# The last 192 FFN rows as chunks of 128 and 64, with side-by-side products on TensorE

## The chip, the core and the metric

One Trainium2 chip, one of its cores. The metric is the device time of one launch in microseconds; a kernel's time is the median of its runs. The kernel before took 2387.53 us (three runs, 2386.7 to 2391.1).

## The reference

One transformer layer on x of shape (2, 1024, 1024): attention, then a feed-forward network (FFN) whose weights are 4-bit numbers with a scale and a zero for each group of 64 input columns.

```python
def dequantize(W_q, scale, zero):
    w = jnp.stack([W_q >> 4 & 15, W_q & 15], axis=-1).reshape(out, half * 2)
    w = (w.reshape(out, -1, 64) - zero[:, :, None]) * scale[:, :, None]
    return w.reshape(out, half * 2)

x = x + _layernorm(attention(_layernorm(x)))          # 32 heads, 8 key heads, causal, rope
n = _layernorm(x)                                     # 2048 tokens x 1024
g = jnp.einsum('bsh,ih->bsi', n, Wg)                  # Wg, Wu: 2752 x 1024
u = jnp.einsum('bsh,ih->bsi', n, Wu)
h = jax.nn.silu(g) * u
x = x + _layernorm(jnp.einsum('bsi,hi->bsh', h, Wd))  # Wd: 1024 x 2752
```

The change touches how the 2752 rows of Wg and Wu, and the 2752 columns of Wd, are cut into chunks.

## The kernel before, in words

The kernel has three phases: projections (`phase_project`), attention (`phase_attention`) and `phase_tail`, which holds the output projection, the FFN and the last normalisation. Each engine has its own program, and semaphores order them. Only `phase_tail` changes.

Numbers are kept as a sum of two float16 parts (high and low), and a product of two such numbers is three matmuls: high x high, high x low, low x high.

**Gate and up products.** The 2752 rows are cut into 22 chunks (`CHUNKS`): 20 of 128 rows and the last two of 96 (`LASTW`), `width(c)` tells which. The products of a chunk with the tokens go by a scheme of seven products (`N_PROD`, `product(e, j)` at L1252 to L1284) in place of eight: the 2048 tokens are two halves, each half is two token blocks of 512 (`TB`), and one evaluation e = (c, b) treats chunk c with token block b of both halves. There are `N_E` = 44 evaluations. Each product is 12 matmuls (four slices k of the input, three terms), so an evaluation is 84 matmuls into four banks of PSUM; evaluations with even and odd e use the one half of PSUM and the other. The factors made from the tokens, `K.X`, fill the tile `region`; product j reads the factor `FACTOR[j]`.

Beside the products, VectorE, ScalarE and GpSimd unpack the next chunk's weights (`unpack`, `shifted`, `scaled`, `combine`, `high`, `low`; lines L1544 to L1569, L1402, L1830) and combine the seven results into h (`keep_m2`, `keep_m1`, `part_u`, `part_v`, `part_w`, `gate1`, `gate2`, `gated1`, `up2`, `gated2`, then `high1`, `high2`, `low1`, `low2`). SyncE stores h to DRAM (`store(e)`, L1161 to L1168), high and low parts for both halves.

**Down products.** The down weights come as 11 groups g (`load_down(g)`, L1144 to L1159: a DMA of packed numbers, L1152, and four of scales and zeros, L1159). A group has the even rows of 256 in the upper four bits and the odd rows in the lower four, which makes two chunks. VectorE unpacks (`down_unpack`, L1619 and L1621), subtracts the zero (`down_shifted`, L1631), multiplies (`down_scaled`, L1636), ScalarE writes the high part (`down_high`, L1445) and VectorE the low part (`down_low`, L1642). Groups pass through a ring of four places (`D_RING`). The results `wd` lie in `region`, over the factors of the tokens, so `down_high` waits until evaluations have ended (L1444: e=42 for chunks under 14, e=43 for the others); ring places 2 and 3 lie there too and wait for the last evaluation.

`down(i, c)` (L1286 to L1309) multiplies token tile i (128 tokens, 16 tiles) with chunk c: three terms times two halves of 512 output columns, six matmuls, added into `D[i % 4]`, a quarter of PSUM. Tiles 0 to 3 run chunk by chunk while the weights are still being unpacked; tiles 4 to 15 each run all 22 chunks in a row. Their h rows are loaded from DRAM by `load_h(tb, place, signal)` (L1170 to L1175) for token block tb = i // 4 in four places of SBUF (`PLACES`), each place for a range of chunks. For token block 0 the ranges are 0 to 6, 7 to 8, 9 to 15 and 16 to 21; for block 1 they are 0 to 11, 12 to 15, 16 to 17 and 18 to 21.

**SyncE's queue** sets the order of all transfers, by hand. At the end of the gate and up products it is: `load_down(0)`, `store(40)`, `store(41)`, `load_down(1)`, then h of block 0 (places 0 and 1), `store(42)`, `load_down(2)` and `load_down(3)` (these wait for the end of all products), `store(43)`, h of block 0 (place 2, then place 3), `load_down(4)` to `load_down(10)`, then, once VectorE has scaled all chunks, two residual loads (L1179) and h of block 1 (place 3, then 0, 1 and 2, these when all of `wd` is ready). Tile 4's first matmul waits for the last of them.

`norm(i)`, `scale_rows(i)` and GpSimd's addition end each tile, and SyncE stores it.

Of the kernel before, what the change touches and what calls it, by code (L numbers as in the profile page):

```python
# [16 lines left out]
ALU = mybir.AluOpType  # L17
AX = mybir.AxisListType

P = 128  # L20
# [15 lines left out]
LASTW = (INTER - GROUPS * GROUP_I) // 2  # L36
# [965 lines left out]
H_SLOT = CHUNKS * 2 * TB  # L1002
N_E = 2 * CHUNKS
D_RING = 4


def phase_tail(nc, K, x, x1_dram, gu_q, gu_sz, down_q, down_sz, h_dram, out):
    with ExitStack() as ctx:
# [77 lines left out]
        wd = K.region[:, 0:CHUNKS * 2 * E].rearrange("p (c x n) -> p c x n", c=CHUNKS, x=2)  # L1086
# [21 lines left out]
        h_out = [sem(f"h_out{i}") for i in range(2)]  # L1108
        dq_in, dz_in = [sem(f"dq_in{i}") for i in range(D_RING)], [sem(f"dz_in{i}") for i in range(D_RING)]
# [8 lines left out]
        width = lambda c: LASTW if c >= 2 * GROUPS else P  # L1118
# [3 lines left out]
        def _(sp):  # L1122
# [4 lines left out]
            def load_chunk(c):  # L1127
                n, k = width(c), c % 2
                o = c // 2 * (4 * P) + k * 2 * n
# [14 lines left out]
            def load_down(g):  # L1144
                w, k = width(2 * g), g % D_RING
# [6 lines left out]
                sp.dma_start(dq[k][0:w, :], down_q[g * P:g * P + w, :]).then_inc(dq_in[k], 16)  # L1152
# [4 lines left out]
                for q in range(w // 32):  # L1157
                    src = down_sz[g * 4 + q:g * 4 + q + 1].rearrange("a x n -> (a x) n")
                    sp.dma_start(dsz[k][q * 32:(q + 1) * 32, :, :], src.partition_broadcast(32)).then_inc(dz_in[k], 16)  # L1159

            def store(e):  # L1161
                c, b = divmod(e, 2)
                w = width(c)
                sp.wait_ge(lo1_ok, e + 1)
                sp.wait_ge(lo2_ok, e + 1)
                for half in range(2):
                    n = half * T + b * TB
                    sp.dma_start(h_dram[c, 0:w, :, n:n + TB], hh[e % 2][half][0:w, :, :]).then_inc(h_out[e % 2], 16)  # L1168

            def load_h(tb, place, signal):  # L1170
                first, last, space = PLACES[tb % 2][place]
                for a, b, n in ((first, min(last, 2 * GROUPS), P), (max(first, 2 * GROUPS), last, LASTW)):
                    for x in range(2 if a < b else 0):
                        src = h_dram[a:b, 0:n, x, tb * TB:(tb + 1) * TB].rearrange("c p n -> p c n")
                        sp.dma_start(space[0:n, a - first:b - first, x, :], src).then_inc(signal, 16)  # L1175
# [16 lines left out]
            for c in range(CHUNKS - 1):  # L1192
# [4 lines left out]
                store(2 * c)  # L1197
                store(2 * c + 1)
            load_down(1)
# [796 lines left out]
```

## Time and profile before

| | before |
|---|---|
| median of three runs | 2387.53 us |
| the profiled execution's own time | 2386.41 us |
| its span (first to last instruction) | 2384.7 us |
| TensorE busy | 2291.1 us, 96% |
| VectorE busy | 1359.2 us, 57% |
| ScalarE busy | 854.6 us, 36% |
| GpSimd busy | 641.0 us, 27% |
| mean granted TensorE clock | 0.993 |

The span is 1.7 us shorter than the execution's own time, and that execution is 1.1 us under the median. Phases in the span: the FFN's gate and up products run from about 1106 to 1915 us, the down products from 1915 to 2376 us. In the profile's rows a line number names a line of the kernel, `out<-in` the tiles written and read, and a time in brackets is the idle time ahead of an instruction with what ended it. The duration of a single matmul in a row (about 380 ns) includes the pipeline's latency: the distance between two starts is the pace.

### The profile page before, as it was taken

What the parts mean: (1) busy time and instruction counts of PE and PEld (TensorE: products, weight loads), DVE (VectorE), ACT (ScalarE), POOL (GpSimd) and SP (SyncE); (2) the same over time, 40 slices, a digit from 0 to 9 for tenths busy, and PEclk for the clock granted to TensorE, in tenths of its full rate; (3) what the DMA queues carried; (4) which work ended last, traced back from release to release, by engine and by line L of the source; (5) the groups of instructions that cost most, each with busy time, mean ns of one, the idle gap of its engine ahead of it and who ended that gap; (6) DMA issues with size and microseconds to landing.
All of it is one profiled execution on the core that took longest, in us unless ns stands there. A gap on an engine that the chain in (4) does not pass through costs nothing.

```text
span 2384.7 us, 48136 instructions
## 1 busy us (share of the span) xinstructions
PE 2291.1 (96%) x20344; PEld 1268.2 (53%) x20437; DVE 1359.2 (57%) x2080; ACT 854.6 (36%) x1375; POOL 641.0 (27%) x491
## 2 busy tenths in 40 slices
PE   6899989999999999999999999999999999999998
PEld 4445557777777764444444444444444544444443
DVE  6644466667677643878766666666666678100100
ACT  3311136777777673334333333323333222000000
POOL 2533332223223221342433333323323200100010
PEclk9999989999999999999999999999999999999999
DMA  4323131221221202222333232232321486614110
GB/s 168 138 92 98 42 115 31 54 52 33 55 48 37 55 22 89 80 88 82 78 89 75 59 80 75 67 80 64 78 73 48 121 213 163 214 36 131 36 36 36
DMA packets 117863, 192.51 MB, mean 81 GB/s; under 512 B 15952, under 2 KB 83280, under 8 KB 114736
## 3 DMA queue, kind: packets, MB, share of 16 engines
q1 hardware_dynamic: 117648, 189.42, 28.2%
q8 instruction: 162, 2.65, 0.5%
q14 instruction: 53, 0.43, 0.1%
HBM read 138.81 MB, written 50.05 MB: 79 GB/s over the span
## 4 chain that ended last, share of the span: by engine, by line
PE 47%; DVE 2%; SPq 2%; DMA 1%; issue 1%; ACT 0%; DVEq 0%; ACTq 0%
PE d_ps L1281 32%; PE d_ps L1307 14%; SPq L1175 1%; DVE wos L1631 1%; DVE region L1642 1%; DMA d_zn<-in_down_sz 1%; DMA held<-h_rows 0%; SPq L1159 0%; DVE wos L1621 0%; DVE wos L1619 0%; DVE wos L1636 0%; SPq L1152 0%; DVE d_o_st L1649 0%; DVE region L1813 0%; ACT region L1457 0%
## 5 line engine op out<-in xcount | busy, mean ns | idle before, releaser
L168 DVE TENSOR_REDUCE mpart<-b_m 128x4 f32<-128x512 f32 x528 | 328.2, 684 | 166.1 <-PE b_m L155 166.0
L1281 PE MATMUL d_ps<-region,d_wc 128*128 128x512 f16 (+1 forms) x1848 | 403.0, 381 | 8.2 <-ACT wos L1408 6.5
L1281 PE MATMUL d_ps<-region,held 128*128 128x512 f16 (+1 forms) x1848 | 400.7, 379 | 0.0
L857 ACT ACTIVATE region<-b_st,k_score 128x512 f32<-128x512 f32 x576 | 349.6, 696 | 87.9 <-PE b_st L801 87.1
L1281 PEld LDWEIGHTS d_ps<-region,d_wc 128*128 128x128 f16 (+1 forms) x1848 | 185.1, 100 | 223.8 <-issue 12.2
L1281 PEld LDWEIGHTS d_ps<-region,held 128*128 128x128 f16 (+1 forms) x1848 | 184.9, 100 | 213.9
L820 PE MATMUL b_av<-region,held 128*32 128x128 f32 x4608 | 233.8, 275 | 0.0
L820 PE MATMUL b_av<-region,b_ones 128*32 128x128 f32 x4608 | 231.3, 273 | 0.0
L661 PE MATMUL a_pr<-region 128*128 128x512 f16 x960 | 217.8, 382 | 0.6 <-ACT held L563 0.6
L1649 DVE BATCH_NORM_STATS2 d_o_st<-d_ps 128x6 f32<-128x512 f32 x32 | 20.7, 689 | 318.7 <-PE d_ps L1307 318.7
L1307 PE MATMUL d_ps<-region,wos 128*128 128x512 f16 (+1 forms) x864 | 188.5, 379 | 1.9 <-DMA held<-h_rows 1.9
L963 POOL TENSOR_SCALAR_AFFINE_SELECT region<-region 128x512 f32<-128x512 f32 x128 | 80.5, 634 | 404.3 <-ACT region L857 404.3
L1320 PE MATMUL d_ps<-wos,region 128*128 128x512 f16 x768 | 172.0, 385 | 10.7 <-ACT d_x L1369 7.2
L801 PE MATMUL b_st<-early,kst 98*128 98x512 f16 x396 | 151.7, 388 | 8.7 <-ACT region L857 4.5
L1843 POOL TENSOR_TENSOR d_xin<-d_xin 128x512 f32<-128x512 f32 (+1 forms) x44 | 71.6, 1627 | 316.3 <-DVE d_xin L1598 316.3
L1830 POOL TENSOR_TENSOR d_x<-wos 128x512 f32<-128x512 f32 (+1 forms) x105 | 147.8, 1423 | 14.3 <-DVE held L1569 7.5
L661 PEld LDWEIGHTS a_pr<-region 128*128 128x128 f16 x960 | 92.2, 98 | 103.2 <-issue 3.0
L1872 POOL TENSOR_TENSOR region<-region 128x1024 f32<-128x1024 f32 x15 | 35.2, 2344 | 401.8 <-ACT region L1457 401.8
L155 PE MATMUL b_m<-kst,early 96*128 96x128 f16 x1392 | 136.9, 221 | 5.3 <-ACT mrow L193 2.4
L1307 PEld LDWEIGHTS d_ps<-region,wos 128*128 128x128 f16 (+1 forms) x864 | 84.3, 98 | 104.3 <-issue 2.4
L820 PEld LDWEIGHTS b_av<-region,b_ones 128*32 128x32 f32 x4608 | 137.9, 110 | 0.0
L820 PEld LDWEIGHTS b_av<-region,held 128*32 128x32 f32 x4608 | 130.2, 110 | 11.3 <-issue 2.2
(214 smaller groups left out, 2966.3 us busy)
## 6 DMA issues: line engine op xcount, KB each, us to landing
early<-q_rows SPq DMA_DIRECT2D x48, 256.0 KB, 4.5
wos<-in_gu_sz SPq DMA_DIRECT2D x40, 256.0 KB, 6.6
h_rows<-d_xin SPq DMA_DIRECT2D x40, 256.0 KB, 2.6
h_rows<-d_x SPq DMA_DIRECT2D x40, 256.0 KB, 3.0
d_zn<-in_gu_sz SPq DMA_DIRECT2D x36, 256.0 KB, 6.8
early<-in_x SPq DMA_DIRECT2D x16, 512.0 KB, 6.1
q_rows<-wos SPq DMA_DIRECT2D x64, 128.0 KB
d_xin<-in_x SPq DMA_DIRECT2D x16, 512.0 KB, 4.2
```

The lines of the kernel that those rows point to most:

```text
L155: last = nc.tensor.matmul(bank[:, h * P:(h + 1) * P], K.qst[u % 3][0:96, h, l * P:(l + 1) * P], K.kst[u % 3][0:96, kt * P:(kt + 1) * P], s ...
L168: nc.vector.tensor_reduce(K.mpart[:, :, l, s - base(l)], bank.rearrange("p (h c) -> p h c", h=GQ), AX.X, ALU.max)\
L661: last = nc.tensor.matmul(PR[k % 2][half][:], whl[j + 1][:, a, c, half * P:(half + 1) * P], K.xT[:, b, c, t * TB:(t + 1) * TB], start=(c = ...
L801: nc.tensor.matmul(ST[G % ST_RING][:], K.kst[u % 3][0:98, kt * P:(kt + 1) * P], K.qst[u % 3][0:98, :, l * P:(l + 1) * P], start=True, stop ...
L820: last = nc.tensor.matmul(AV[bank % 2][h * DH:(h + 1) * DH, x, l % 2, :], lhs, p32[:, G % RING, h * P:(h + 1) * P], start=(first and x == ...
L857: nc.scalar.activation(p32[:, G % RING, :], ST[G % ST_RING][:], ACT.Exp, scale=K.k_score[:, place_of(u)[1] // 2:place_of(u)[1] // 2 + 1]). ...
L963: nc.gpsimd.affine_select(out=d, in_=d, compare_op=ALU.is_ge, fill=0.0, base=0, pattern=[[0, GQ], [1, P]], channel_multiplier=-1).then_inc ...
L1281: last = nc.tensor.matmul(bank(e, j)[0:w, :], wc[c % 2][:, j, a, k, 0:w], K.X[:, 4 * b:4 * b + 4, FACTOR[j], x, k, :], start=(j in OPENS a ...
L1307: last = nc.tensor.matmul(D[i % 4][:, h * 512:(h + 1) * 512], h_at(i // 4, c)[0:w, a, cols], wd[0:w, c, b, h * 512:(h + 1) * 512], start=( ...
L1320: last = nc.tensor.matmul(Y[i % 2][:, h * 512:(h + 1) * 512], K.ctxT[:, i // 2, i % 2, a, c, :], K.wohl[:, c, b, h * 512:(h + 1) * 512], s ...
L1830: nc.gpsimd.tensor_tensor(wsum_of(c)[:, q % 2, 0:n], wf_of(c)[:, a, 0:n], wf_of(c)[:, b, 0:n], op).then_inc(w_sum, 1)
L1843: nc.gpsimd.tensor_tensor(t[0:n, :], t[0:n, :], g2[0:n, :], ALU.mult).then_inc(h2_ok, 1)
```

## The change

The last 192 rows become a chunk of 128 (chunk 20) and one of 64 (chunk 21). There are still 22 chunks, but 43 evaluations: e=40 and e=41 are chunk 20 with the two token blocks, and e=42 is chunk 21 with both token blocks at once. There each matmul has 64 columns of weights, and the two blocks' matmuls alternate, writing PSUM partitions 0 to 63 and 64 to 127 of the same bank. The work on the results (VectorE, ScalarE, GpSimd) then treats 128 partitions, whose halves belong to different token blocks.

In the down projection of chunk 21, h's 64 rows are loaded twice, into partitions 0 to 63 and 64 to 127; the weights of the first term pair are laid out as high part on partitions 0 to 63 and low part on 64 to 127, so that the terms high x high and high x low are one product of 128 rows. The third term (low part of h) uses 64 rows: partitions 0 to 63 for the first half of the output columns, 64 to 127 for the second. Six matmuls become four.

The packed rows of the last two chunks come as groups 10 and 11 (two loads of 64 rows, four of 32 rows), and `down_unpack` then takes two and four instructions. The chunks of `wd` are placed in `region` in the order in which e=42 frees the factors (`D_SLOTS`, `freed_by`). SyncE's order changes: `load_down(1)` goes ahead of `store(41)`, the last store is `store(42)` with four transfers, it comes behind h of block 0, place 2, and place 3 waits for it. Tiles 2 and 3 go ahead of tiles 0 and 1 in the first chunks of the down products. The unpacking of down chunks 0 to 3 is spread over e=41 and e=42 in place of e=42 and e=43.

```diff
-LASTW = (INTER - GROUPS * GROUP_I) // 2
-N_E = 2 * CHUNKS
+HW = P // 2
+N_E = 2 * CHUNKS - 1
+D_SLOTS = sorted(range(2 * CHUNKS), key=lambda s: (FACTOR.index(s % N_PROD), s // N_PROD))
+def freed_by(c):
+    return N_PROD * (N_E - 1) + 1 + FACTOR.index(D_SLOTS[2 * c + 1] % N_PROD)
+def packed_of(c):
+    return c // 2 if c < 2 * GROUPS else c - GROUPS
...
-        width = lambda c: LASTW if c >= 2 * GROUPS else P
+        width = lambda c: HW if c == CHUNKS - 1 else P
...
             def store(e):
...
+                    if e < N_E - 1:
+                        n = half * T + b * TB
+                        sp.dma_start(h_dram[c, :, :, n:n + TB], hh[e % 2][half][:, :, :]).then_inc(h_out[e % 2], 16)
+                    else:
+                        for b in range(2):
+                            n = half * T + b * TB
+                            sp.dma_start(h_dram[c, 0:HW, :, n:n + TB], hh[e % 2][half][b * HW:(b + 1) * HW, :, :])\
+                                .then_inc(h_out[e % 2], 16)
...
                 store(2 * c)
+                if c + 2 == CHUNKS:
+                    load_down(1)
                 store(2 * c + 1)
-            load_down(1)
...
-            store(2 * CHUNKS - 2)
             load_down(2)
             load_down(3)
-            store(2 * CHUNKS - 1)
-            sp.wait_ge(mm, N_PROD * N_E)
             sp.wait_ge(h_out[0], 32 * PLACES[0][2][1])
             load_h(0, 2, h_in[2])
+            store(N_E - 1)
             sp.wait_ge(h1_ok, N_E)
-            sp.wait_ge(h_out[0], 32 * PLACES[0][3][1])
+            sp.wait_ge(h_out[0], H_OUT[0])
             load_h(0, 3, h_in[3])
-            for g in range(4, GROUPS + 1):
+            for g in range(4, GROUPS + 2):
                 load_down(g)
...
+                blocks = ((0, 0), (HW, 1)) if e == N_E - 1 else ((0, b),)
...
                 for k in range(NC // 2):
                     for a, x in ((0, 0), (0, 1), (1, 0)):
-                        last = nc.tensor.matmul(bank(e, j)[0:w, :], wc[c % 2][:, j, a, k, 0:w],
-                                                K.X[:, 4 * b:4 * b + 4, FACTOR[j], x, k, :],
...
+                        for p, b in blocks:
+                            last = nc.tensor.matmul(bank(e, j)[p:p + w, :], wc[c % 2][:, j, a, k, 0:w],
+                                                    K.X[:, 4 * b:4 * b + 4, FACTOR[j], x, k, :],
...
+                else:
+
                     for h in range(2):
-                        last = nc.tensor.matmul(D[i % 4][:, h * 512:(h + 1) * 512], h_at(i // 4, c)[0:w, a, cols],
...
+                        nc.tensor.matmul(out[h], h_at(i // 4, c)[:, 0, cols], wd[c][0][:, h * 512:(h + 1) * 512],
+                                         start=False, stop=False)
+                    for h in range(2):
+                        last = nc.tensor.matmul(out[h], h_at(i // 4, c)[h * HW:(h + 1) * HW, 1, cols],
+                                                wd[c][1][h * HW:(h + 1) * HW, h * 512:(h + 1) * 512], start=False, stop=True)
...
-                    for i in (2 * pair, 2 * pair + 1):
+                    for i in (2 - 2 * pair, 3 - 2 * pair):
...
             def down_high(c):
-                n = width(c)
                 act.wait_ge(d_mul, c + 1)
-                act.wait_ge(mm, N_PROD * (N_E - 1 if c < 14 else N_E))
...
+                act.wait_ge(mm, freed_by(c))
+                last = c == CHUNKS - 1
+                ins = nc.scalar.activation(wd[c][last], dwf[:, c % 2, :], ACT.Copy, scale=K.sc[:, SD:SD + 1])
+                if last:
+                    ins = nc.scalar.activation(wd[c][0][0:HW, :], dwf[0:HW, c % 2, :], ACT.Copy, scale=K.sc[0:HW, SD:SD + 1])
...
+                n = P if g < GROUPS else HW if g == GROUPS else 32
+                for i, p in enumerate(range(0, P, n)):
+                    if (c if g < GROUPS else i) % 2 == 0:
+                        ins = nc.vector.tensor_scalar(dnib[p:p + n, :], dq[k][p:p + n, :], 4, 15, ALU.logical_shift_right,
+                                                      ALU.bitwise_and)
```

## Rows read from the trace of the kernel before

**Rows 1.** The page: busy times (part 1) and the chain by line (part 4).
```profile
PE 2291.1 (96%) x20344; PEld 1268.2 (53%) x20437; DVE 1359.2 (57%) x2080; ACT 854.6 (36%) x1375; POOL 641.0 (27%) x491
...
PE d_ps L1281 32%; PE d_ps L1307 14%; SPq L1175 1%; DVE wos L1631 1%; DVE region L1642 1%; DMA d_zn<-in_down_sz 1%; DMA held<-h_rows 0%; SPq L1159 0%; DVE wos L1621 0%; DVE wos L1619 0%; DVE wos L1636 0%; SPq L1152 0%; DVE d_o_st L1649 0%; DVE region L1813 0%; ACT region L1457 0%
```

**Rows 2.** Timeline of TensorE: start, us, instruction, count [idle before, ended by].
```profile
1022.40 6.89 PE L1320 MATMUL d_ps<-wos,region 128*128 128x512 f16 x24 [5.46 <-ACT d_x L1369]
...
1878.82 36.42 PE L1281 MATMUL d_ps<-region,held 128*96 128x512 f16 x168
1915.08 31.24 PE L1307 MATMUL d_ps<-region,d_wc 128*128 128x512 f16 x144
...
1954.44 10.54 PE L1307 MATMUL d_ps<-region,d_x 128*128 128x512 f16 x48 [2.05 <-DVE region L1642]
...
2034.24 15.70 PE L1307 MATMUL d_ps<-region,wos 128*128 128x512 f16 x72 [1.91 <-DMA held<-h_rows]
...
2370.98 5.35 PE L1307 MATMUL d_ps<-region,d_xin 128*128 128x512 f16 x24
```

**Rows 3.** Timeline of SyncE's queue (DMA issues) from store(41) to the residual loads.
```profile
1883.05 1.20 SPq L1168 DMA_DIRECT2D h_rows<-d_x  x2
...
1915.28 0.36 SPq L1152 DMA_DIRECT2D region<-in_down_q  x1
...
1920.40 1.21 SPq L1168 DMA_DIRECT2D h_rows<-d_x  x2
...
1934.78 0.59 SPq L1152 DMA_DIRECT2D held<-in_down_q  x1
...
2010.34 0.82 SPq L1179 DMA_DIRECT2D region<-x_rows  x2
```

**Rows 4.** Timeline of VectorE, and ScalarE's last down_high.
```profile
1918.80 1.27 DVE L1642 SCALAR_TENSOR_TENSOR region<-wos,sc,region 128x1024 f16<-128x1024 f32 x1
...
1950.10 1.23 DVE L1631 TENSOR_TENSOR wos<-wos,d_zn 128x1024 f32<-128x1024 int32 x1 [3.13 <-DMA d_zn<-in_down_sz]
...
2005.82 0.68 DVE L1621 TENSOR_SCALAR wos<-region 96x1024 int32<-96x1024 int32 x1
...
2007.83 1.22 DVE L1631 TENSOR_TENSOR wos<-wos,region 96x1024 f32<-96x1024 int32 x1
...
2010.23 2.58 DVE L1642 SCALAR_TENSOR_TENSOR region<-wos,sc,region 96x1024 f16<-96x1024 f32 x2
...
2010.34 1.15 ACT L1445 ACTIVATE region<-wos,sc 96x1024 f16<-96x1024 f32 x1 [3.26 <-DVE wos L1636]
```

**Rows 5.** The chain that ended last, 1700 to 2100: start, us, what.
```profile
1936.81 13.21 DMA d_zn<-in_down_sz
...
2026.83 7.28 DMA held<-h_rows
```

**Rows 6.** Timeline of TensorE in attention: around one run of 32-column matmuls.
```profile
902.30 0.39 PE L801 MATMUL b_st<-early,kst 98*128 98x512 f16 x1 [0.19 <-ACT region L857]
902.62 0.43 PE L820 MATMUL b_av<-region,held 128*32 128x128 f32 x8
...
905.05 0.40 PE L820 MATMUL b_av<-region,b_ones 128*32 128x128 f32 x8
905.38 0.39 PE L801 MATMUL b_st<-early,kst 98*128 98x512 f16 x1
```

**Rows 7.** Windows: stretch, us, busy of PE, PEld, DVE, ACT, POOL; PEclk, DMA share, GB/s.
```profile
1022.20:1025.40 3.20, 3.00 (x8) 1.08 (x9) 3.17 (x3) 1.61 (x2) 1.69 (x1) 0.50 0.00 0
...
1929.50:1939.50 10.00, 10.00 (x48) 4.50 (x47) 9.63 (x10) 2.30 (x2) 0.00 (x0) 1.00 1.09 345
...
1894.00:1900.00 6.00, 6.00 (x30) 3.41 (x29) 2.71 (x4) 1.75 (x3) 1.64 (x1) 1.00 1.04 329
```

**Rows 8.** DMA issues, 1840 to 2050: count, KB each, median us to landing.
```profile
h_rows<-d_xin SPq DMA_DIRECT2D x4, 192.0 KB, 2.7
```

**Rows 9.** Groups of weight loads by form, 1700 to 2380: count | busy, mean ns | idle.
```profile
L1307 PEld LDWEIGHTS d_ps<-region,wos 128*128 128x128 f16 x768 | 75.0, 98 | 92.9 <-issue 2.4
```

More of the change, by code:

```diff
@@ L1151, in load_down @@
                     sp.wait_ge(d_nib, 2 * (g - D_RING + 1))
-                sp.dma_start(dq[k][0:w, :], down_q[g * P:g * P + w, :]).then_inc(dq_in[k], 16)
+                rows, n, at = (P, P, g * P) if g < GROUPS else ((HW, HW, g * P) if g == GROUPS else (32, 32, GROUPS * P + HW))
+                for p in range(0, P, n):
+                    sp.dma_start(dq[k][p:p + n, :], down_q[at:at + rows, :]).then_inc(dq_in[k], 16)
                 if g < 2:
@@ L1156, in load_down @@
                     sp.wait_ge(d_mul, 2 * (g - D_RING + 1))
-                for q in range(w // 32):
-                    src = down_sz[g * 4 + q:g * 4 + q + 1].rearrange("a x n -> (a x) n")
+                for q in range(4):
+                    row = g * 4 + q if g < GROUPS else 4 * GROUPS + (q % 2 if g == GROUPS else 2)
+                    src = down_sz[row:row + 1].rearrange("a x n -> (a x) n")
                     sp.dma_start(dsz[k][q * 32:(q + 1) * 32, :, :], src.partition_broadcast(32)).then_inc(dz_in[k], 16)
@@ L1645, in norm @@
+                ins.then_inc(d_lo, 1)
             def norm(i):
@@ L1739, in _ @@
                 first = b == 0 and c + 1 < CHUNKS
-                second = b == 1 and c + 1 < CHUNKS
+                second = b == 1
+                ahead = e == N_E - 2
                 if first:
@@ L1762, in _ @@
                     low(c + 1, 3)
-                elif b == 0:
-                    down_unpack(1)
-                    down_scaled(0)
-                else:
+                    if ahead:
+                        down_unpack(0)
+                else:
+                    down_low(0)
+                    down_unpack(2)
                     down_shifted(2)
-                    down_scaled(2)
                 part_w(e, 0)
@@ L1787, in _ @@
                     low(c + 1, 5)
-                elif b == 0:
-                    down_unpack(2)
+                    if ahead:
+                        down_shifted(0)
+                else:
+                    down_unpack(3)
+                    down_shifted(3)
                 part_w(e, 2)
@@ L1792, in _ @@
                     scaled(c + 1, 3)
+                elif ahead:
+                    down_scaled(0)
+                elif not second:
+                    down_scaled(3)
                 gated1(e)
@@ L1796, in _ @@
                 up2(e)
+                if ahead:
+                    down_unpack(1)
                 low1(e)
@@ L1953, in chunked @@
 def chunked():
-    starts = range(0, INTER, GROUP_I)
-    return [np.arange(s + c, min(s + GROUP_I, INTER), 2) for s in starts for c in range(2)]
+    full = GROUPS * GROUP_I
+    last = [np.concatenate([np.arange(a + c, b, 2) for c in range(2)]) for a, b in ((full, full + P), (full + P, INTER))]
+    return [np.arange(s + c, s + GROUP_I, 2) for s in range(0, full, GROUP_I) for c in range(2)] + last
 def kernel(**inputs):
```

145 lines of the change are left out of this document (65 added, 80 removed).

## The prediction

> **What bounds the kernel now.** I read the page first: TensorE is busy for 96% of the span, and two of its lines, L1281 (the gate and up products) and L1307 (the down products), are 46% of the chain that ended last [rows 1]. Then I read the timeline of TensorE around the place of the change. The reader should see that the up products run without a gap: each evaluation e (one 128-wide or 96-wide chunk against one token block) is 84 matmuls of 512 columns, and the 168 matmuls of e=42 and e=43 last from 1878.82 to 1915.08, 36.26 us, that is 0.216 us each and 18.13 us for an evaluation, for 96 columns of weights as for 128. The down products start at 1915.08 (I call the end of the up products T; before, T=1915.2) and run at the same 0.216 us, with two waits of note, 2.05 and 1.91 us [rows 2].
>
> The second wait is the telling one. Token tiles i=0 to 3 are worked through beside the unpacking of the down weights, and tile 4 waits for h rows. The chain view runs from T not through TensorE but through other queues: SyncE's issues, a transfer of down scales that lands at 1950.1, then VectorE without a pause (one chunk per 4.44 us: the subtractions at 1950.10 and 2007.83 are 13 chunks apart), then the h loads that land at 2034.1 [rows 3 to 5]. So TensorE has only 1.9 us less work than this side chain. Whatever TensorE is spared between T and 2034 can't come out, and whatever lengthens the side chain goes into the time.
>
> **Up products.** 336 matmuls of 96 columns (4 evaluations) become 168 of 128 columns (e=40, 41) and 168 of 64 columns in e=42. Before, 72.5 us; e=40 and 41 are still 36.26 us. If the two token blocks run side by side, e=42 is 84 pairs, 18.13 us; if not, 168 turns, 36.3 us. The trace shows side-by-side products in attention: matmuls of 32 weight columns to four groups of PSUM partitions. Eleven rows of eight lie between 902.62 and 905.05, so eight take 0.221 us and one 28 ns, while its 128 moving columns need 54 ns alone at the pace of 512 in 0.216 [rows 2, 6]. I take 84 x 0.216 = 18.13 us. A price for a change of tile shape comes from the same rows: from a 98x128 matmul to the first 32-wide one 0.32 us instead of 0.216, back 0.33 instead of 0.22, so 0.10 and 0.11 us. **T moves by -18.13 + 0.1 = -18.0 us.** The Trainium skill (TensorEngine Tiling (Array Packing), Key Properties) says that a change of tiling mode drains TensorE but gives no price; the rows give the 0.1 us.
>
> **Is everything ready 18 us sooner?** Loads of h for chunks 0 to 8 are issued behind store(41), about 1884 [rows 3], and no longer share the queue with the second down load, which now goes out an evaluation earlier. They are 2.3 MB; at 329 GB/s [rows 7] that is 7 us, done near 1893, before the new T of 1897. VectorE now prepares down chunks 0 to 3 in e=41 and e=42. In e=42 I count 7 steps of the gate (0.6 to 0.75 us) and 11 of the down weights (0.6 to 1.28), some 16 us of 18.1; down_low(2) then ends at about T+6.2 instead of T+4.9 [rows 4]. TensorE wants chunk 2 at T+5.2 (24 matmuls at 0.216), so it waits about 1 us, which lies beside the side chain and costs nothing. Pair order 2,3 before 0,1 only follows the parity of the last evaluation.
>
> **The h store in SyncE's queue.** After T, SyncE issues down groups 2 and 3, the h load of place 2, store(42), the h load of place 3 and then group 4, whose scales open VectorE's long run. Before, the token blocks of one parity were stored an evaluation earlier, so place 3 waited for nothing and the queue never ran empty from 1915.28 to the issue of group 4 at 1934.78 [rows 3]. Now store(42) holds both blocks, and place 3 must wait until it has landed, behind all that was queued; group 4 is queued behind that wait. A store on an empty queue took 2.7 us to land [rows 8], little of it data (0.4 MB at 345 GB/s is 1.1 us) [rows 7]. I take 2.2 us of empty queue, and 0.26 MB more (the store is 0.52 MB instead of 0.39, place 3 1.57 instead of 1.44): 0.8 us. **Together +3.0 us; bounds 1 and 6** (the gap hidden, or twice paid, at the landing and the fresh start).
>
> **VectorE's run.** Chunk 20 is unpacked by two instructions of 64 partitions and chunk 21 by four of 32, instead of one each. An unpack costs 0.6 us beside its neighbours, whatever its partitions (96 here) [rows 4]: 4 more are +2.4 us. The high part of chunk 21 is two ScalarE instructions; down_low(20) covers one of them (1.28 us against 1.15, [rows 4]), the second shows: +1.1 us. SyncE meanwhile issues 6 h loads instead of 4 between the residual loads at 2010.34 and place 0, about 1 us that lies beside that 1.1, and the loads hold 0.13 MB more: +0.4. **Together +3.9 us** (bounds 3 and 5). One more down group (1.5 MB) is loaded while VectorE is the slower side; hidden.
>
> **The wait ahead of tile 4.** The rows land at 2034.1 - 18.0 + 3.0 + 3.9 = 2023.0. TensorE is free at 2032.3 - 18.0 - 1.7 (four short last chunks, below) + about 3 (the waits for chunks 6 and 7 grow with group 4) = 2015.6. It idles 7.4 us instead of 1.9. After an idle time of 5.46 us at 1022 the granted clock was 0.50 (the 1.2 GHz level) for 1022.2 to 1025.4, and 24 matmuls took 6.89 us instead of 5.35 [rows 2, 7]: **+1.55 us**, bounds 0 and 1.6. The skill (TensorE: Matmul & The Clock Gate, Part 1) says that the clock halves after idleness and needs sustained work to return, which agrees.
>
> **Down products.** In chunk 21 six matmuls become two of 128 rows and two of 64 rows in different halves of the array. No row of before shows 64-row products. Side by side, one chunk is 3 turns plus two changes of shape: 0.65 + 0.21 = 0.86 us instead of 1.30, -0.43. In series 1.08, -0.22; with no price for the change of shape -0.65. I take -0.43, nearest to the attention rows. Only tiles 4 to 15 count: **12 x 0.43 = -5.2 us** (bounds -2.6 and -7.8). For tiles 0 to 3 it only lengthens the wait.
>
> **Sum.** -18.0 + 3.0 + 3.9 + 1.55 - 5.2 = -14.7 us. The profiled execution took 2386.4 us, span 2384.7; it becomes 2371.7. The median of the three runs lies 1.1 us above it: **2372.8 us**. Best terms together (-18 + 1 + 3 + 0 - 7.8) give 2365.7, worst (-18 + 6 + 5 + 1.6 - 2.6) 2379.5.
>
> **Rivals.** (A) Slower: the products do not run side by side in these shapes, neither the 64-column pairs nor the 64-row pairs. T stays (+0.2), the side chain still costs 3.0 + 3.9 and 1.55, and the down products give 2.6: +6.1 us, 2393.6. The point is the pace in e=42: at 168 turns of 0.216 the change is a loss, at 84 a gain, and it breaks even where a pair takes about 0.39 us. Against it stand the attention rows; for it, that none of those is 64 wide. 5%.
> (B) The weight loads of a pair aren't hidden. A weight load takes 98 ns at 128 columns [rows 9]; 168 of them bare are 16.5 us, so +1.8 us and 2389.3. In attention each 28 ns step has a load of its own, which speaks against it. The skill (TensorE: Matmul & The Clock Gate, Part 3) says that a weight load overlaps running matmuls "only when row_grp differs", and a pair by columns shares its rows; that rule would lead here, the attention rows do not follow it. 5%.
> (C) The side chain does not bind: transfers catch up, and all of TensorE's savings come out, -18.0 - 16 x 0.43 = -24.9 us, 2362.6. It needs VectorE's run to start 9 us sooner than I see. 9%.
> (D) The store wait costs far more than 6 us, because its landing and the restart of a loaded queue are slower than on an empty one; at 9 us the time is 2378.8, at 12 us 2381.8. 11%.
> My forecast has 70%.
>
> **Chances.** A measurement of this kernel can tell about 0.2%, 4.8 us. The forecast, C and nearly all of D are faster: 0.89. B and the rest of D within: 0.06. A slower: 0.05. The range 2364 to 2381 holds the forecast's bounds and most of D, and leaves out C, A and B, just under 2 in 10.
>
> **What would show it.** In the trace of after: e=42 with 168 matmuls in 18.2 us (36 in rival A, 25 to 35 in B); VectorE's first wait for group 4's scales at T+38 instead of T+34.9; four unpacks of 32 partitions; TensorE idle 6 to 9 us ahead of tile 4 and the granted clock at 0.50 behind it; one tile of down products in 28.1 us instead of 28.5. If TensorE idles 2 us or less there, the side chain was misjudged (C). If a tile takes 28.3 us, the 64-row pairs run in series.

## The result and the profile after

| | before | after |
|---|---|---|
| median | 2387.11 us (2386.39 to 2391.1, 4 runs) | 2373.91 us (2370.48 to 2374.37, 4 runs) |
| ratio, 95% interval | | 0.9938, 0.9925 to 0.9950 |
| the profiled execution, its span | 2386.41, 2384.7 us | 2373.75, 2372.0 us |
| TensorE busy | 2291.1 us | 2271.4 us |

The changed kernel is 13.2 us faster; 14.7 us were forecast (2372.8 us). TensorE's work fell by some 25 us at the full clock: 18.0 in the up products and 16 times 0.43 in the down products. It is busy for only 19.7 us less, because two stretches of it ran at the lower clock (2.9 and 2.1 us more, in the rows at 1934.46 and 2024.88 below). So about 12 us of what it was spared did not come out.

The timeline of TensorE in the changed kernel (start, us, instruction, count, idle time before it), which answers to [rows 2]:

```profile
1878.66 18.32 PE L1309 MATMUL d_ps<-region,held 128*64 128x512 f16 x168
1896.91 5.35 PE L1336 MATMUL d_ps<-region,d_wc 128*128 128x512 f16 x24
1903.16 26.07 PE L1336 MATMUL d_ps<-region,d_wc 128*128 128x512 f16 x120 [0.89 <-DVE region L1676]
1934.46 8.25 PE L1336 MATMUL d_ps<-region,d_wc 128*128 128x512 f16 x24 [5.23 <-DVE region L1676]
...
2024.88 17.77 PE L1336 MATMUL d_ps<-region,wos 128*128 128x512 f16 x72 [5.34 <-DMA held<-h_rows]
...
2054.14 0.59 PE L1341 MATMUL d_ps<-region,d_xin 128*128 128x512 f16 x2
2054.67 0.39 PE L1344 MATMUL d_ps<-region,d_xin 64*128 64x512 f16 x2
2054.99 5.35 PE L1336 MATMUL d_ps<-region,wos 128*128 128x512 f16 x24
```

The first two rows are the gain in the up products: 168 matmuls of 64 columns start at 1878.66 and are followed 18.25 us later, where 168 of 96 columns took 36.26. The last three are the new chunk 21 of a tile: from 2054.14 to 2054.99, 0.85 us where six matmuls took 1.30. The row at 2024.88 is the price: TensorE idles 5.34 us ahead of tile 4 (1.91 before), and its next 72 matmuls take 17.77 us instead of 15.70. The row at 1934.46 shows the same a stage earlier, at chunk 6: after 5.23 us of idle time, 24 matmuls take 8.25 us instead of 5.35, with the granted clock at 0.50 from 1934.5 to 1940. That stretch lies beside the side chain, so it only shortens the wait ahead of tile 4.

The timeline of SyncE's queue, for [rows 3]: the store of e=42 and what stands behind it.

```profile
1897.02 0.35 SPq L1169 DMA_DIRECT2D region<-in_down_q  x1
...
1902.16 1.03 SPq L1199 DMA_DIRECT2D held<-h_rows  x2
1903.30 11.13 SPq L1190 DMA_DIRECT2D h_rows<-d_xin  x4
1920.17 0.36 SPq L1199 DMA_DIRECT2D wos<-h_rows  x1
...
1923.65 0.58 SPq L1169 DMA_DIRECT2D held<-in_down_q  x1
...
2000.80 0.82 SPq L1206 DMA_DIRECT2D region<-x_rows  x2
```

Here T is the start of the first down matmul, 1896.91 (1915.08 before; the prediction's T=1915.2 is 0.1 us off). The store's issue is held up by the full queue (11.13 us), and SyncE then stands still until 1920.17, T+23.3. Group 4 goes out at T+26.7; before, it went out at T+19.7. The windows between (us, busy of TensorE, weight loads, VectorE, ScalarE, GpSimd, then granted clock, DMA share, GB/s) show the queue running dry, and last the clock behind tile 4's wait:

```profile
1916.00:1918.00 2.00, 2.00 (x11) 0.88 (x10) 1.97 (x2) 0.00 (x0) 0.00 (x0) 1.00 1.09 356
1918.00:1920.00 2.00, 2.00 (x11) 0.88 (x9) 2.00 (x3) 1.15 (x1) 0.00 (x0) 1.00 0.44 148
1920.00:1922.00 2.00, 2.00 (x11) 0.94 (x10) 1.83 (x3) 0.00 (x0) 0.00 (x0) 1.00 0.32 44
...
2025.00:2028.40 3.40, 3.40 (x9) 1.18 (x8) 0.90 (x3) 1.30 (x2) 1.02 (x1) 0.50 0.72 293
```

The timeline of VectorE, for [rows 4]: its waits for group 4, the unpacks of chunk 21, and the last low part.

```profile
1901.82 1.28 DVE L1676 SCALAR_TENSOR_TENSOR region<-wos,sc,region 128x1024 f16<-128x1024 f32 x1
...
1932.52 0.69 DVE L1650 TENSOR_SCALAR wos<-held 128x1024 int32<-128x1024 int32 x1 [9.90 <-DMA held<-in_down_q]
...
1937.85 1.23 DVE L1666 TENSOR_TENSOR wos<-wos,d_zn 128x1024 f32<-128x1024 int32 x1 [3.44 <-DMA d_zn<-in_down_sz]
...
1994.07 0.67 DVE L1650 TENSOR_SCALAR wos<-region 32x1024 int32<-32x1024 int32 x1
...
1996.15 0.69 DVE L1653 TENSOR_SCALAR wos<-region 32x1024 int32<-32x1024 int32 x1
...
2003.03 1.28 DVE L1679 SCALAR_TENSOR_TENSOR region<-wos,sc,region 64x1024 f16<-64x1024 f32 x1 [1.06 <-ACT region L1476]
```

Before, the two waits for group 4 were 4.51 and 3.13 us, and the scales landed at T+35.0. Now they land at T+40.9. Unpacking 32 partitions takes 0.67 to 0.69 us, as 96 or 128 do.

### The profile page after: what moved, and what is told of

Read it like the earlier page. It is cut to its first block, busy times and chain, and to the rows that moved or that the text cites. A ratio compares the mean times of both kernels' runs of the same rounds, so it can differ in the third digit from the quotient of the medians.

```text
span 2372.0 us, 48066 instructions
## 1 busy us (share of the span) xinstructions
PE 2271.4 (96%) x20312; PEld 1248.7 (53%) x20405; DVE 1356.7 (57%) x2076; ACT 854.0 (36%) x1370; POOL 637.9 (27%) x489
## 4 chain that ended last, share of the span: by engine, by line
PE 46%; DVE 2%; SPq 2%; DMA 1%; issue 1%; ACT 0%; DVEq 0%; ACTq 0%
PE d_ps L1309 32%; PE d_ps L1336 14%; DVE wos L1666 1%; DVE region L1676 1%; SPq L1199 1%; DMA d_zn<-in_down_sz 1%; SPq L1190 0%; DMA held<-h_rows 0%; DMA h_rows<-d_xin 0%; DVE wos L1653 0%; DVE wos L1650 0%; PE d_ps L1341 0%; SPq L1177 0%; SPq L1201 0%; PE d_ps L1344 0%
## 5 line engine op out<-in xcount | busy, mean ns | idle before, releaser
L1309 PE MATMUL d_ps<-region,d_wc 128*128 128x512 f16 x1848 | 403.3, 380 | 8.3 <-ACT wos L1442 6.6
L1309 PE MATMUL d_ps<-region,held 128*128 128x512 f16 (+1 forms) x1848 | 382.6, 379 | 0.0
L1309 PEld LDWEIGHTS d_ps<-region,d_wc 128*128 128x128 f16 x1848 | 181.0, 98 | 228.2 <-issue 12.8
L1309 PEld LDWEIGHTS d_ps<-region,held 128*128 128x128 f16 (+1 forms) x1848 | 173.8, 99 | 207.0 <-issue 0.4
L1336 PE MATMUL d_ps<-region,wos 128*128 128x512 f16 x816 | 180.9, 382 | 5.3 <-DMA held<-h_rows 5.3
L1882 POOL TENSOR_TENSOR d_xin<-d_xin 128x512 f32<-128x512 f32 x43 | 69.9, 1626 | 309.0 <-DVE d_xin L1627 309.0
L1336 PEld LDWEIGHTS d_ps<-region,wos 128*128 128x128 f16 x816 | 79.3, 98 | 103.3 <-issue 10.7
## 6 DMA issues: line engine op xcount, KB each, us to landing
q_rows<-wos SPq DMA_DIRECT2D x64, 128.0 KB
```

The costliest lines, as they stand in the source:

```text
L1309: last = nc.tensor.matmul(bank(e, j)[p:p + w, :], wc[c % 2][:, j, a, k, 0:w], K.X[:, 4 * b:4 * b + 4, FACTOR[j], x, k, :], start=(j in OPE ...
L1336: nc.tensor.matmul(out[h], h_at(i // 4, c)[:, a, cols], wd[c][b][:, h * 512:(h + 1) * 512], start=(c == 0 and a == b), stop=False)
L1882: nc.gpsimd.tensor_tensor(t[:], t[:], g2[:], ALU.mult).then_inc(h2_ok, 1)
```

## The experiments

A few waits upstream of the change differ by up to 2.6 us from run to run (e=40 began between 1842.31 and 1844.93), so the traces are compared from T. The medians are each compared with the kernel before on the same chip.

| kernel | T | group 4's scales | tile 4 | idle ahead of it | end of span | ratio to before |
|---|---|---|---|---|---|---|
| before | 1915.08 | T+35.0 | T+119.2 | 1.91 | T+469.6 | 1 |
| changed | 1896.91 | T+40.9 | T+128.0 | 5.34 | T+475.1 | 0.9938 (0.9925 to 0.9950) |
| e8, changed again | 1899.53 | T+40.6 | T+127.1 | 4.80 | T+474.7 | 0.9927 (0.9910 to 0.9943) |
| e1, blocks apart | 1904.27 | T+41.2 | T+127.3 | 4.42 | T+474.1 | 0.9962 (0.9948 to 0.9976) |
| e5, same columns | 1915.96 | T+38.8 | T+125.6 | 5.11 | T+473.1 | 1.0007 (0.9998 to 1.0017) |
| e6, same rows | 1898.39 | T+38.8 | T+124.9 | 3.18 | T+472.5 | 0.9936 (0.9922 to 0.9951) |
| e7, one unpack | 1897.70 | T+43.0 | T+126.8 | 3.37 | T+472.8 | 0.9916 (0.9901 to 0.9931) |
| e2, store first | 1897.35 | T+37.2 | T+124.1 | 5.19 | T+471.3 | 0.9911 (0.9896 to 0.9926) |
| e3, group 4 early | 1898.54 | no wait | T+118.8 | 1.38 | T+463.9 | 0.9897 (0.9882 to 0.9912) |
| e4, before with group 4 early | 1917.45 | no wait | no wait | 0 | T+464.5 | 0.9973 (0.9962 to 0.9983) |
| e9, group 4 third | 1899.37 | no wait | T+118.5 | 4.63 | T+465.0 | 0.9901 (0.9878 to 0.9923) |
| e10, third and one unpack | 1899.54 | no wait | T+114.6 | 1.30 | T+460.7 | 0.9886 (0.9866 to 0.9905) |
| e11, third and low part early | 1897.21 | no wait | T+120.1 | 4.66 | T+467.5 | 0.9901 (0.9884 to 0.9917) |

### e1: the two blocks one after the other

```diff
-                for k in range(NC // 2):
-                    for a, x in ((0, 0), (0, 1), (1, 0)):
-                        for p, b in blocks:
+                for (p, b), k in [(pb, k) for pb in blocks for k in range(NC // 2)]:
+                    for a, x in ((0, 0), (0, 1), (1, 0)):
+                        for _ in range(1):
```

> The changed kernel, but in e=42 each product runs its 12 matmuls of token block 0 and then its 12 of token block 1, in place of taking turns. Theory 1 (the gain of the up products is that the two blocks' matmuls run side by side): e=42 takes 168 turns of 0.216 us, 36.3 us instead of 18.25, everything behind it moves by 18.0 us, and the time is 2373.9 + 18.0 = 2392, over the kernel before. Rival (the shorter e=42 comes from something else, such as 64 columns being cheaper by themselves): e=42 well under 36 us, down to 18.3, and the time between 2374 and 2385.

Measured: 2380.16 us, and neither theory's number. The timeline of TensorE, and two windows at the start of e=42, of the instructions on the tile of PSUM alone (the count of matmuls is in the first brackets):

```profile
1878.72 25.61 PE L1309 MATMUL d_ps<-region,held 128*64 128x512 f16 x168
1904.27 31.38 PE L1336 MATMUL d_ps<-region,d_wc 128*128 128x512 f16 x144
```

```profile
1878.70:1880.40 1.70, 1.70 (x9) 0.91 (x9) 1.33 (x2) 0.00 (x0) 1.00 0.00 0
...
1880.40:1881.48 1.08, 1.08 (x11) 0.64 (x9) 0.00 (x0) 0.00 (x0) 1.00 0.06 15
```

e=42 took 25.55 us, not 36.3. The windows show why: after eight matmuls alone, eleven start in 1.08 us, twice the pace (the nine of the first window take in the last one of e=41). In the single starts, the ninth matmul begins at 1880.475 and another at 1880.481, and the next three turns are pairs too, 30 ns apart; then four start alone, and the pattern comes back with each run of twelve, about eight turns each. In one column group a matmul takes a turn of 0.216 us (e5, below), so the two of a pair go to different columns: the first four of one block's run start beside the last four of the other block's run, ahead of matmuls that stand before them in the program. A mark in the trace agrees: of a product's 24 matmuls only the last one raises a semaphore, and in the first product that one is the 27th to start, at 1882.879: three of the next product started before it. 14 runs that overlap by four are 116 turns, 25.1 us at 0.216. Putting the blocks apart does not keep them apart; a cleaner control was needed.

### e5: both blocks in the same columns

```diff
-                            last = nc.tensor.matmul(bank(e, j)[p:p + w, :], wc[c % 2][:, j, a, k, 0:w],
+                            last = nc.tensor.matmul(bank(e, j)[0:w, :], wc[c % 2][:, j, a, k, 0:w],
```

> The changed kernel, but in e=42 both token blocks write PSUM partitions 0 to 63, so their matmuls go to the same columns of the array; everything else, order and count too, is as in the changed kernel. Left out: the result of the second block of the last 64 rows. The run with the blocks apart took 25.6 us for e=42, not 36.3. Theory 1a (two column groups run beside each other even when their matmuls stand 12 apart in the queue, and one column group takes one matmul per 0.216 us): here e=42 takes 168 turns, 36.3 us, tile 4 comes 18 us later, 2392. Rival (a 64-column matmul is cheaper by itself, and side by side isn't needed): about 18 to 26 us, 2374 to 2381.

Measured: 2391.62 us against 2389.94 for the kernel before. The timeline of TensorE:

```profile
1879.58 36.45 PE L1309 MATMUL d_ps<-region,held 128*64 128x512 f16 x168
1915.96 31.39 PE L1336 MATMUL d_ps<-region,d_wc 128*128 128x512 f16 x144
```

The same 168 matmuls in the same order take 36.38 us, and the whole gain of the kernel is gone. So a 64-column matmul is no cheaper than one of 128, and the two column groups side by side are what halves e=42. The columns of the array and the partitions of PSUM change together in this edit; which of the two forbids the pairs, no run separates.

### e6: both 64-row matmuls in the same rows

```diff
-                        last = nc.tensor.matmul(out[h], h_at(i // 4, c)[h * HW:(h + 1) * HW, 1, cols],
-                                                wd[c][1][h * HW:(h + 1) * HW, h * 512:(h + 1) * 512], start=False, stop=True)
+                        last = nc.tensor.matmul(out[h], h_at(i // 4, c)[0:HW, 1, cols],
+                                                wd[c][1][0:HW, h * 512:(h + 1) * 512], start=False, stop=True)
```

> The changed kernel, but the two 64-row matmuls of chunk 21 both use partitions 0 to 63, so they can't run beside each other. Theory 4 (they run side by side in the changed kernel, for a half of the array each): a tile takes 0.21 us more, 28.28 instead of 28.07, and the stretch from tile 4 to the end 12 x 0.21 = 2.6 us more, about 2376.5; nothing changes ahead of tile 4, since the side chain hides it. Rival (they are in series already, or the change of shape is what costs): no difference.

Measured: 2374.98 us; the ratio can't be told from that of e8. The trace can tell it, as the distance between tiles. Timeline of TensorE, start of tile 5 and of tile 6 in this kernel, then in e8 (whose last row is cut off by the end of the window):

```profile
2051.00 0.60 PE L1344 MATMUL d_ps<-region,d_xin 64*128 64x512 f16 x2
2051.53 15.71 PE L1336 MATMUL d_ps<-region,wos 128*128 128x512 f16 x72
...
2079.80 15.71 PE L1336 MATMUL d_ps<-region,wos 128*128 128x512 f16 x72
```

```profile
2057.14 15.71 PE L1336 MATMUL d_ps<-region,wos 128*128 128x512 f16 x72
...
2085.20 15.07 PE L1336 MATMUL d_ps<-region,wos 128*128 128x512 f16 x69
```

A tile takes 28.27 us here and 28.06 in e8: 0.21 us, one turn. So the two 64-row matmuls do run side by side in the changed kernel. In its trace they start 4 ns apart, 0.31 us after the matmul before them and 0.32 ahead of the next, where 0.216 is the pace: 0.20 us for the two changes of shape.

### e2: the store ahead of place 2

```diff
+            store(N_E - 1)
             sp.wait_ge(h_out[0], 32 * PLACES[0][2][1])
             load_h(0, 2, h_in[2])
-            store(N_E - 1)
             sp.wait_ge(h1_ok, N_E)
```

> The changed kernel with one edit in SyncE's queue: store(42) ahead of the h load of place 2, as the last store was before. Theory 2 (group 4 lands late because SyncE waits for a store that is last in a full queue): the store lands while place 2 is still being loaded, the wait is over about T+16, group 4 is issued at T+19 to T+21 instead of T+26.6, VectorE's run starts 5 to 6 us sooner, TensorE's idle time ahead of tile 4 stays near 5 us since its own waits for chunks 6 and 7 shrink as well, and the time falls by about 5 us to 2369. Rival (the 0.26 MB more and the transfers' own rates make group 4 late): 2373 to 2374.

Measured: 2369.09 us, theory 2's number, though VectorE's run started 3.7 us sooner and not 5 to 6. SyncE's queue and VectorE's wait:

```profile
1902.45 2.65 SPq L1190 DMA_DIRECT2D h_rows<-d_xin  x4
1905.14 1.20 SPq L1199 DMA_DIRECT2D held<-h_rows  x2
1914.96 0.36 SPq L1199 DMA_DIRECT2D wos<-h_rows  x1
...
1919.09 0.58 SPq L1169 DMA_DIRECT2D held<-in_down_q  x1
```

```profile
1934.56 1.22 DVE L1666 TENSOR_TENSOR wos<-wos,d_zn 128x1024 f32<-128x1024 int32 x1 [3.28 <-DMA d_zn<-in_down_sz]
```

The wait ends at T+17.6 instead of T+23.3, group 4 goes out at T+21.7 instead of T+26.7, its scales land at T+37.2 instead of T+40.9, and tile 4 comes 3.9 us sooner from T. These are single executions, and the order of the changed kernel was traced in six (changed, e8, e1, e5, e6, e7): group 4 goes out between T+25.1 and T+28.8, and its scales land between T+38.8 and T+43.0. e2 lies ahead of all six in both, by 1.6 to 5.8 us in the scales.

The DMA engines show what went away. Their busy share, read in windows of 1 us from T+10 to T+32 and added up as what is missing to 1.05, falls short by 0.8 us in the kernel before, 3.8 in the changed kernel, 3.4 to 5.4 in the other five of its order, and 0.6 in e2. So with the store first the queue no longer runs dry, which is worth 3.2 us here. The scales still come 2.2 us later than before, with no empty stretch.

### e3 and e4: group 4 before the end of the up products

```diff
+            load_down(4)
             load_down(2)
             load_down(3)
+            store(N_E - 1)
             sp.wait_ge(h_out[0], 32 * PLACES[0][2][1])
             load_h(0, 2, h_in[2])
-            store(N_E - 1)
+            load_down(5)
             sp.wait_ge(h1_ok, N_E)
             sp.wait_ge(h_out[0], H_OUT[0])
             load_h(0, 3, h_in[3])
-            for g in range(4, GROUPS + 2):
+            for g in range(6, GROUPS + 2):
                 load_down(g)
```

e4 does the same in the kernel before (group 4 ahead of group 2, group 5 ahead of place 3).

> The changed kernel with down group 4 loaded before the end of the up products (its ring place is free once chunks 0 and 1 are scaled), store(42) ahead of place 2, and group 5 ahead of the wait for that store. Theory 3 (between T and tile 4 the side chain sets the time, and its slack is VectorE's two waits for group 4, 9.90 and 3.44 us): VectorE's run has no wait for group 4, the h rows of block 1 land 13 us sooner, about 2012, TensorE gets to tile 4 at about 2013.5 and is now the bound, the clock doesn't drop behind it (1.9 us back), and the time is about 2361. Rival (TensorE is held back elsewhere, or h loads of block 0 come too late because group 4 and 5 went ahead of them): 2366 or more.

> The kernel before with the same idea: group 4 loaded ahead of groups 2 and 3, group 5 ahead of place 3. Theory 3: there TensorE had only its waits of 0.70, 2.05 and 1.91 us to give back, 4.7 us, so 2382.5; the side chain has come to bind only in the changed kernel. Rival (the early load is worth the same in either kernel): 2374.

Measured: 2365.74 us for e3 and 2383.36 for e4, both against 2389.78. In e4 the waits of TensorE behind T are all gone; from T to the end it takes 464.5 us instead of 469.6, 5.1 us. In e3 it is 463.9 instead of 475.1, 11.2 us. The medians say that e3 is 24.0 us below the kernel before; theory 3's 2361 is 26.1 below it on the first chip, the rival's 2366 21.1, so e3 lies between the two. Nor are e3 and e4 quite the same edit: e3 also puts the store ahead of place 2, which alone gave 3.8 us from T to the end (e2). Without it some 7.4 us are left, still more than 5.1. The early load is worth more in the changed kernel, where the side chain is what sets the time up to tile 4. VectorE's waits in e3 show what is missing:

```profile
1909.01 0.69 DVE L1652 TENSOR_SCALAR wos<-region 128x1024 int32<-128x1024 int32 x1 [4.29 <-DMA region<-in_down_q]
1913.24 1.23 DVE L1668 TENSOR_TENSOR wos<-wos,region 128x1024 f32<-128x1024 int32 x1 [3.53 <-DMA region<-in_down_sz]
```

Group 2, needed first, now lands behind group 4, at T+14.7 instead of T+10.0.

### e9, e10, e11: group 4 behind group 3

```diff
             load_down(2)
             load_down(3)
+            load_down(4)
+            store(N_E - 1)
             sp.wait_ge(h_out[0], 32 * PLACES[0][2][1])
             load_h(0, 2, h_in[2])
-            store(N_E - 1)
+            load_down(5)
...
-            for g in range(4, GROUPS + 2):
+            for g in range(6, GROUPS + 2):
                 load_down(g)
```

> The changed kernel with the order of SyncE's queue after the up products: groups 2, 3 and 4, store(42), h of place 2, group 5, then the wait for the store and place 3. In the run with group 4 ahead of T, the scales of group 2 landed at T+14.7 instead of T+9.9, behind group 4 and the h loads. Theory 3a (that delay was the price of going too early): here VectorE's run begins at T+9.9 and has no wait for group 4, tile 4 is reached at about T+114 instead of T+128 (changed kernel) and T+118.8 (group 4 ahead of T), with no idle time over 3 us and no drop of the clock; from T to the end of the span about 460 us instead of 475, and a time of about 2359. Rival (a transfer bound: the bytes between T and T+45 are the same, so some group or h load comes late whatever the order): 464 us from T or more, 2363 and over.

Measured: 2364.28 us, with runs from 2360.97 to 2372.43. Theory 3a falls. VectorE's run does begin at T+9.2, but its waits are now for groups 5 and 6:

```profile
1908.61 1.23 DVE L1668 TENSOR_TENSOR wos<-wos,region 128x1024 f32<-128x1024 int32 x1 [2.45 <-DMA region<-in_down_sz]
1936.26 1.23 DVE L1668 TENSOR_TENSOR wos<-wos 128x1024 f32<-128x1024 int32 x1 [1.28 <-DMA wos<-in_down_sz]
1945.07 0.69 DVE L1652 TENSOR_SCALAR wos<-region 128x1024 int32<-128x1024 int32 x1 [1.90 <-DMA region<-in_down_q]
1949.25 1.23 DVE L1668 TENSOR_TENSOR wos<-wos,region 128x1024 f32<-128x1024 int32 x1 [2.29 <-DMA region<-in_down_sz]
```

Tile 4 comes at T+118.5, as in e3 (T+118.8). In these two orders the choice is only which group is late.

e10 adds one unpack for each of the last two chunks (the edit of e7, below).

> The kernel with group 4 third, and one unpack instruction each for chunks 20 and 21. Left out: the right nibbles for half of the last 192 rows of the down weights. In the changed kernel the same four instructions were worth about 2.7 us. Theory 3 (with group 4 third the side chain is about level with TensorE): they are worth the part of it by which tile 4 still waits for h, 0 to 1.5 us. Rival (VectorE's instructions cost their time wherever they stand): again 2.7 us.

Measured: 2360.70 us. Tile 4 in e9, then in e10:

```profile
2017.91 17.13 PE L1338 MATMUL d_ps<-region,wos 128*128 128x512 f16 x72 [4.63 <-DMA held<-h_rows]
```

```profile
2014.18 15.70 PE L1338 MATMUL d_ps<-region,wos 128*128 128x512 f16 x72 [1.30 <-DMA held<-h_rows]
```

In e10 it starts at T+114.6, 3.9 us sooner than in e9, and its idle time is 1.30 instead of 4.63. From VectorE's last wait for a group (group 6's scales) to the residual loads it is 42.26 us instead of 45.29: the four instructions took 3.0 of the 3.9 us, and the other 0.9 are transfers that landed sooner in this execution. The side chain still binds here, so the four instructions are worth all that they take; the expectation of 0 to 1.5 rested on theory 3a and fell with it. The medians (3.6 us apart) agree, though their intervals overlap.

e11 moves `down_low(2)` ahead of `up2(42)`.

> The kernel with group 4 third, and down_low(2) ahead of up2(42) in VectorE's order instead of behind low2(42). It is aimed at the 0.9 us that TensorE waits for chunk 2 in the changed kernel. Theory (TensorE is the bound now): that wait is gone and the time falls by up to 0.9 us. Rival (the side chain binds, or the results of e=42 come late for tiles 0 and 1): no gain, or a wait of like size at the first matmul of tile 0.

Measured: 2365.82 us. The wait for chunk 2 is gone, and tile 4 waits all the same:

```profile
1897.21 36.43 PE L1338 MATMUL d_ps<-region,d_wc 128*128 128x512 f16 x168
...
2017.31 17.96 PE L1338 MATMUL d_ps<-region,wos 128*128 128x512 f16 x72 [4.66 <-DMA held<-h_rows]
```

So the rival held: tile 4 still starts when the h rows land, and not when TensorE gets there. A wait of 0.9 us that lies beside the side chain costs nothing. The time alone could not show this: 0.9 us is less than the width of the intervals, and tile 4 even came 1.6 us later than in e9, since group 6's scales landed at T+51.4 instead of T+49.9.

### e7: one unpack instruction each, in the changed kernel

```diff
-                n = P if g < GROUPS else HW if g == GROUPS else 32
+                n = P
                 for i, p in enumerate(range(0, P, n)):
```

> The changed kernel with one unpack instruction each for chunks 20 and 21 in place of two and four. Left out: the right nibbles for half of their rows, so the last 192 rows of the down weights are wrong. Theory 3 (VectorE's run is on the path that sets the time, though VectorE is busy for 57% of the span): four instructions less, the run is 2.7 us shorter, tile 4 comes 2.7 us sooner, TensorE idles 2.6 us there instead of 5.3, and if the granted clock then stays at 1.00 another 1.7 to 2.1 us come back: 2371.2 down to 2369. Rival (VectorE has slack): 2373.9, as the changed kernel.

Measured: 2371.10 us, a ratio of 0.9916 against 0.9927 for e8, which is 2.6 us (3.2 by the medians), and the intervals alone do not settle it. In the trace VectorE's run, from its first step with group 4's scales to SyncE's residual loads, is 59.92 us (1940.73 to 2000.65) against 62.95 in e8 (1940.11 to 2003.06), 3.0 us less. Group 4 happened to land 2.4 us later in this execution, so tile 4 comes only 0.3 us sooner from T; but the clock stays up behind its idle time of 3.37 us. e10 against e9 is the clearer pair.

### e8: the changed kernel once more

> The changed kernel itself, on the same chip as the three beside it, so that their differences aren't those of chips. All theories: a ratio to the kernel before of 0.9925 to 0.995, and from the end of the up products to the end of the span 475 us.

Measured: 2374.29 us, 0.9927, T+474.7: as in the first measurement of the changed kernel, on the chip of e5 to e7.

## Why the prediction was right, and where its terms were off

The sum against the two profiled executions, each term in us:

| term | forecast | measured |
|---|---|---|
| end of the up products, T | -18.0 | -18.2 (1896.91 against 1915.08) |
| the store in SyncE's queue, T to group 4's scales | +3.0 (1 to 6) | +5.9 (40.9 against 35.0) |
| VectorE's run and the h loads, scales to tile 4 | +3.9 (3 to 5) | +2.9 (87.0 against 84.1) |
| the clock behind tile 4's wait | +1.55 (0 to 1.6) | +2.1 (17.77 against 15.70) |
| down products of tiles 4 to 15 | -5.2 | -5.4 (the rest of T to the end) |
| sum | -14.7 | -12.7 (2372.0 against 2384.7) |

**The up products** went as forecast, by the attention rows: the pairs take the pace of a single matmul. e5 shows that rival A was a real one: with only the up products in series the time is 2391.6 us; 2393.6 was worked out with the down products in series too. Rival B, bare weight loads, did not happen: 168 loads of 64 columns passed in 18.25 us. The Trainium skill (TensorE: Matmul & The Clock Gate, Part 3) says that a weight load overlaps running matmuls only when the row group differs; here the row group was the same and only the columns differed, and the trace does not agree.

**The side chain** did bind, and rival C did not happen. e3 and e4 show it from both sides, e10 and e11 by what is worth something and what is not: VectorE's four short instructions are worth the 3.0 us that they take in e10, and TensorE's own wait of 0.9 us is worth nothing in e11. That wait was forecast at about 1 us and measured at 0.89.

**The store** is the term that was mis-sized, at 3.0 us where 5.9 were measured, and 3.8 to 8.0 in the six executions of this order. It had two parts. The empty queue was put at 2.2 us and measured 3.0 more than before (3.8 against 0.8, from the windows under e2), with up to 5.4 in e7. The rest was put at 0.8 us, for 0.26 MB more at 345 GB/s; it is 2.9 us here and 2.2 in e2, where the queue never ran dry. Part of that is the rate: while scales and zeros are in the queue the windows show some 210 to 250 GB/s, at which 0.26 MB take 1.0 to 1.2 us. Where the remaining 1 to 2 us come from stays open. One candidate is SyncE itself: behind the wait it issues six h loads (3.5 us, from 1920.17 to 1923.65) ahead of group 4, and they no longer run ahead of the transfers.

**VectorE's run** grew by 2.7 us (62.95 against 60.24, 2.4 forecast). The four instructions cost 3.0 us, since a short unpack beside another one holds VectorE for 0.7 us and not for the 0.6 of the row that was read; a wait of 0.48 us that stood in the kernel before at 2003.42 is gone. From the residual loads to tile 4 it was 24.08 us against 23.90, so the 1.5 us added for ScalarE's second instruction, two more h loads and their bytes did not come out. The trace shows how far they got: VectorE's last low part waits 1.06 us for ScalarE, and place 0 is issued 4.33 us behind the residual loads instead of 2.87, 1.5 us later. But from there on the queue is full in both kernels (DMA share 0.97 to 1.09), and the last h load is issued 15.08 us behind the residual loads against 14.98. The delay stood beside a full queue. What let the transfers catch up, no run separates.

**The clock** fell for longer than in the row that I took: there 3.2 us at 0.50, here 4.2 us of matmuls (2024.88 to about 2029.1), since it had fallen while TensorE still idled (mean 0.67 in the window from 2021.0 to 2024.8). The price lies over the upper bound that I gave, which was the one row there was. Behind idle times of 4.4 to 5.3 us (the changed kernel, e1, e2, e5, e8, e9, e11) the 72 matmuls of tile 4 took 17.1 to 18.2 us, behind 1.3 to 3.4 us (e3, e6, e7, e10) 15.70. The waits further ahead show that the length of the last one does not settle it alone: in e5, 24 matmuls took 6.98 us instead of 5.35 behind 3.68 us, and in e6, 48 took 12.22 instead of 10.52 behind 2.15 us, with a wait of 2.73 us and 24 matmuls at full pace just ahead of it.

**The idle time ahead of tile 4** was forecast at 7.4 us, with 6 to 9 as the sign, and was 5.34 (3.2 to 5.3 in the six). The h rows came at T+128.0 where T+125.8 was forecast. TensorE was through with its four tiles at T+122.6 and not at T+118.4: its waits grew by 4.2 us instead of 3, and the sum had no term for the clock behind chunk 6's wait (2.9 us). VectorE got group 4's scales at T+40.9 where T+38 was the sign. The signs for e=42 (18.25 us), for the unpacks and for a tile (28.06 us) came true.

**The down products** take 0.85 us per chunk 21, where 0.86 was forecast, and 28.06 us a tile.

The misses lie both ways (+2.9, -1.0, +0.5, and -0.2 twice), which is luck: they leave 2.0 us between the profiled executions, while the store's term is nearly twice what was forecast. The median is only 1.1 us off, because 1.1 us had been added for a median above the profiled execution, and after the change that distance was 0.2.

The best kernels here beat both: e3 with 0.9897 (0.9882 to 0.9912) and e9 with 0.9901 (0.9878 to 0.9923) of the kernel before, some 24 us, where the change alone gives 13.2 and 15.7 by its two medians. Between these two nothing is settled. Tile 4 still waits for h rows in both (1.38 and 4.63 us), so the side chain is their bound up to there: group loads behind T, then VectorE.

## What to carry to other kernels

When TensorE is at 96%, ask what else runs from the same starting point to the same end, and how little slack it has: 18 us saved on TensorE moved a second chain's start along, and most of what the change added to that chain (a wait in a DMA queue, four short unpacks) went straight into the time; only what stood beside a full DMA queue did not. A wait put in front of queued DMA issues costs at least the time for which the queue runs dry (3.0 us here). The remedy is in the order of the queue: what can go ahead of the wait goes there, the store itself first (e2), then the group that opens the chain (e3, e9). And a second chain has to be priced at the rates of its own stretch, not at the best rate in the trace.

## What the runs showed of the hardware

Column groups need no strictly alternating order to run side by side. With runs of twelve matmuls to one half of the columns and then twelve to the other, four of each run started beside the last four of the run before (25.55 us for 168, 116 turns), so ahead of matmuls that stand earlier in the program. Taking turns gives the full 84 turns in 18.25 us, one column group alone 36.38.

Two 64-row matmuls in different halves of the rows, with 128 columns each and different banks of PSUM, start 4 ns apart, and putting them in the same half costs 0.21 us (e6). A change from full to 64-row shapes and back costs 0.20 us in all (0.31 and 0.32 us between starts where 0.216 is the pace); for columns the rows of attention gave 0.10 and 0.11.

Unpacking 1024 numbers takes VectorE 0.67 to 0.69 us on 32, 64, 96 or 128 partitions.
